# Fillers, a mean taken out of the weights, and a gate bank of its own: one transformer layer on eight cores

## The chip, the cores and the metric

The kernel runs on all eight cores of one Trainium2 chip. Each core takes 4 of the 32 sequences and computes them alone; the cores exchange nothing. The metric is device time in microseconds of the slowest core, from one launch. A measurement is the median of several executions; the profile is of one further execution.

## The reference

One layer, in float32, over x of shape (32, 512, 256):

```
x = x + attention(layernorm(x)) @ wo.T      # 16 query heads, 4 key heads of 64,
                                            # q and k RMS-normed, causal window of 128
h = layernorm(x)
gate = softmax(h @ gate_w.T)                # 8 experts
t    = einsum('nh,erh->ner', h, lora_U)     # rank 16 per expert
out  = x + h @ weight.T + einsum('ne,eor,ner->no', gate, lora_V, t) / 16
```

The three products with h share one matrix, w_ffn, of 256 rows and 392 columns: 256 of `weight`, 128 of lora_U, 8 of gate_w. The layernorm of h subtracts the row's mean and divides by the row's deviation. The division is applied late (as a scale per row, h_rstd). The subtraction can be done on h, or on w_ffn: h minus its mean, times W, is h times (W minus the mean of each of W's columns).

## The kernel before

A core works on 16 tiles of 128 tokens, four to a sequence. Everything is written out by hand: each engine has its own list of instructions, and semaphores order them. A step T of the main loop, the same on all engines, works on several tiles at once: it transposes and projects tile T, takes scores of tile T-2, probabilities of T-3, the output projection of T-4, the transposes of h of T-5, and the FFN of T-6. Three closing steps and a function `last_tiles` on each engine finish the last three tiles, called a, b and c (13, 14 and 15).

The matrix products are split: each operand is a rounded part (`_h`) and a remainder (`_l`), and `three` multiplies high by high, high by low and low by high (the lines L839, L840, L841). ScalarE makes the high parts, VectorE the remainders. For the weights that happens once, at the start: `high_weights(n)` on ScalarE, `low_weights(n)` on VectorE, where n counts the loads: 0 and 1 the first half of the q columns, 2 the k and v columns, 3 the second half of q, 4 w_ffn, 5 w_o, 6 lora_V. All loads go through SP's single queue, in the order of its program; the tiles of x are in the same queue.

For a tile, TensorE transposes the centred x (`xc`), ScalarE rounds the transposed tile to `xT_h`, VectorE writes `xT_l`, and then the projections follow. `keep_busy(n)` issues n matmuls of ident by ident whose result nobody reads; they stand in the program where TensorE would pause. The trace counts an fp32 matmul as two passes.

After the output projection VectorE adds x (`add_x`, L656: this is x1), takes statistics and centres (`centre_h`, L673); TensorE transposes hc, the parts are written, and `project_ffn` gives 392 columns in one bank of PSUM. Then the gate: `gate_max`, `gate_max_normed`, ScalarE's `gate_exp` with its sum, `gate_inverse`, `gate_share` (exponentials times the inverse), `gate_t` (t times the share); TensorE transposes that (`transpose_tg`), it is split again, `add_lora` adds three passes onto the same bank, and `add_x1` (L724) writes the row's result, which SP stores.

The end of TensorE's program, before:

```
project_ffn(b)
freed(pe, (s_htl, b))
transpose_h(c)
keep_busy(3, B_Y)
freed(pe, (s_ob, a))
project_ffn(c)
freed(pe, (s_ttl, a))
transpose_tg(b)
keep_busy(2, B_Y)
add_lora(b)
...
transpose_tg(c)
```

Of the kernel before, what the change touches and what calls it, by code (L numbers as in the profile page):

```python
# [11 lines left out]
P = 128  # L12
# [17 lines left out]
CONSTANTS = 7  # L30
# [14 lines left out]
def live(t):  # L45
    return 0 <= t < TILES
# [37 lines left out]
def layer(nc, x, w_qkv, w_o, w_ffn, w_v, norm_w, out):  # L84
    ctx = ExitStack()
    with ctx:
# [20 lines left out]
        ident, bar_later, bar_earlier = sb("ident", [P, P]), sb("bar_later", [P, P]), sb("bar_earlier", [P, P])  # L107
# [5 lines left out]
        xc, hc = sb("xc", [P, 2, DIM]), sb("hc", [P, 2, DIM])  # L113
# [17 lines left out]
        g_negmax, g_den, g_rden, gate = sb("g_negmax", [P, DEEP, 1]), sb("g_den", [P, DEEP, 1]), sb("g_rden", [P, DEEP, 1]), sb("gate", [P, DEEP, EXPERTS])  # L131
# [9 lines left out]
        B_O, B_HT, B_TGT = 4, 7, 3  # L141
# [7 lines left out]

        def ffn_of(T, begin, end):  # L150
            return ps[:, ffn_bank(T), begin:end]

        def gate_max_raw(T):
            return ffn_of(T, FFN_OUT, FFN_OUT + 1)

        def gate_exps(T):
            return ffn_of(T, FFN_OUT + EXPERTS, FFN_OUT + 2 * EXPERTS)

        s_w, s_nwl = [sem(f"weight{n}_loaded") for n in range(WEIGHT_PARTS)], sem("norm_weights_loaded")
        s_const, s_mask, s_nw = (sem(n) for n in ("constants_set", "masks_set", "norm_product_set"))  # L160
# [14 lines left out]
        s_o, s_x1, s_hst, s_hmv, s_hc, s_hve, s_hrstd, s_ht, s_hth, s_htl = (sem(n) for n in ("o_projected", "x1_done", "h_stats_done", "h_mean_done", "h_centred", "h_var_done", "h_rstd_done", "h_transposed", "hT_high", "hT_low"))  # L175
        s_ffn, s_gneg, s_gmax, s_gexp, s_grd, s_gate, s_tg, s_tt, s_tth, s_ttl, s_lv = (sem(n) for n in ("ffn_projected", "gate_raw_max_done", "gate_max_done", "gate_exp_done", "gate_rden_done", "gate_done", "t_gated", "t_transposed", "tgT_high", "tgT_low", "lora_added"))
# [31 lines left out]
        def _(sp):  # L208
# [30 lines left out]
            def step(T):  # L239
# [23 lines left out]
        def _(pool):  # L263
# [58 lines left out]
            pool.wait_ge(s_const, 4)  # L322
# [30 lines left out]
        def _(act):  # L353

            def high_weights(n):
                act.wait_ge(s_w[n], 16)
                nc.scalar.activation(WEIGHTS[n][1], plain(n), ACT.Copy, scale=1.0 / RANK if n == W_V else 1.0).then_inc(s_wh[n], 1)
# [106 lines left out]
            def gate_exp(T):  # L464
                if live(T):
                    act.wait_ge(s_gmax, done(T))
                    nc.scalar.activation(gate_exps(T), ffn_of(T, DIM + ER, FFN_OUT), ACT.Exp, bias=g_negmax[:, T % DEEP], scale=h_rstd[:, T % DEEP], accum_out=g_den[:, T % DEEP]).then_inc(s_gexp, 1)

            def high_tg(T):
                if live(T):  # L470
# [3 lines left out]
                    nc.scalar.activation(tgT_h[:, T % 2], ps[:, B_TGT, 0:P], ACT.Copy).then_inc(s_tth, 1)  # L474
# [37 lines left out]
            def last_tiles():  # L512
# [5 lines left out]
                gate_exp(b)  # L518
                high_tg(b)
                gate_exp(c)  # L520
# [7 lines left out]
        def _(dve):  # L528

            def low_weights(n):  # L530
                dve.wait_ge(s_wh[n], 1)
                nc.vector.tensor_tensor(WEIGHTS[n][2], plain(n), WEIGHTS[n][1].bitcast(F32), ALU.subtract).then_inc(s_wl[n], 1)

# [134 lines left out]
            def centre_h(T):  # L668
                if live(T):
                    dve.wait_ge(s_hmv, done(T))  # L670
                    if live(T - 2):
                        dve.wait_ge(s_ht, done(T - 2))
                    nc.vector.tensor_scalar(hc[:, T % 2], x1[:, T % DEEP], h_mv[:, T % DEEP, 0:1], None, ALU.subtract).then_inc(s_hc, 1)  # L673

# [11 lines left out]
            def gate_max(T):  # L686
                if live(T):
                    dve.wait_ge(s_ffn, done(T))
                    nc.vector.tensor_reduce(gate_max_raw(T), ffn_of(T, DIM + ER, FFN_OUT), AX.X, ALU.max, negate=True).then_inc(s_gneg, 1)
# [12 lines left out]
            def gate_share(T):  # L702
# [412 lines left out]
```

## Time and profile before

| | |
|---|---|
| median of 3 runs | 310.12 us (309.89 to 310.24) |
| the profiled execution | 310.46 us |
| span of its slowest core, core 5 | 308.7 us |
| spans of all cores | 307.2 to 308.7 us |
| TensorE busy | 297.3 us, 96% of the span |
| ScalarE, VectorE, GpSimd busy | 243.3, 214.2, 210.5 us |
| DMA | 11.62 MB, mean 38 GB/s |

The span runs from the first to the last instruction of a core; the profiled execution's time has a little more around it. Busy shares are of the span. TensorE's passes are pipelined, so the busy time of one (0.28 us for 256 columns) is longer than the step from one to the next. Granted clock is the share of full speed that the trace gives for TensorE.

### The profile page before, as it was taken

Reading aid. Unit: us, or ns where it says so; the run is one execution under the profiler, and the core shown is the slowest. Engines: PE = TensorE matmul, PEld = TensorE weight load, DVE = VectorE, ACT = ScalarE, POOL = GpSimd, SP = SyncE. Lnnn points to the kernel's source line nnn. Section 1 sums busy time; section 2 is a strip of 40 time slices with the busy share of each in tenths; the row PEclk is TensorE's granted clock in tenths of the full one; section 3 lists DMA queues with packets and bytes.
Section 4 is the critical chain, followed back from the end, with each engine's and each line's share of the span. In section 5 each row is a group of like instructions: output and inputs, shape, how many; then the busy total and the mean of one; then the engine's idle time right before and its main releaser. Section 6 shows DMA issues by size and latency. Waiting matters only on the chain.

```text
span 308.7 us, 9303 instructions; the slowest of 8 cores (307.2 to 308.7 us)
## 1 busy us (share of the span) xinstructions
PE 297.3 (96%) x2944; PEld 263.6 (85%) x2944; DVE 214.2 (69%) x1010; ACT 243.3 (79%) x840; POOL 210.5 (68%) x253
## 2 busy tenths in 40 slices
PE   6978999999999999999999999999999999989995
PEld 6956778989898989889898989889898989988984
DVE  6388767576765778587765778677665868586463
ACT  3389999888977888887987889787988789887321
POOL 5077999878869585867968585866968585846110
PEclk9999999999999999999999999999999999999999
DMA  6940100100001020100102021000101010100001
GB/s 166 293 117 8 36 1 3 38 16 23 16 1 53 0 71 3 56 14 12 44 2 70 3 87 36 28 10 3 53 1 53 3 52 3 36 1 20 19 8 45
DMA packets 11568, 11.62 MB, mean 38 GB/s; under 512 B 1664, under 2 KB 10752, under 8 KB 11520
## 3 DMA queue, kind: packets, MB, share of 16 engines
q1 hardware_dynamic: 11520, 11.03, 12.1%
q8 instruction: 25, 0.41, 0.7%
q14 instruction: 23, 0.19, 0.2%
HBM read 5.25 MB, written 2.10 MB: 24 GB/s over the span
## 4 chain that ended last, share of the span: by engine, by line
PE 86%; POOL 6%; issue 3%; DVE 3%; ACT 2%; POOLq 0%; ACTq 0%
PE ps L839 14%; PE ps L841 13%; PE ps L840 13%; PE ps L884 10%; PE ps L917 10%; PE ps L845 8%; PE ps L893 8%; PE ps L965 4%; PE ps L925 3%; PE ps L902 2%; POOL q_r L279 2%; POOL soft L310 1%; ACT soft L428 1%; DVE soft L621 1%; POOL q_raw L286 1%
## 5 line engine op out<-in xcount | busy, mean ns | idle before, releaser
L428 ACT ACTIVATE soft<-soft,neg_max 128x160 f32<-128x160 f32 (+4 forms) x256 | 102.1, 409 | 9.6 <-DVE neg_max L621 9.6
L310 POOL TENSOR_TENSOR soft<-soft,rden 128x512 f32<-128x512 f32 x64 | 66.6, 1042 | 33.3 <-DVE rden L628 33.3
L621 DVE CUSTOM_DVE_ANT_0 soft<-ps,mask_band 128x160 f32<-128x160 f32 (+4 forms) x256 | 58.6, 299 | 18.7 <-PE ps L884 18.7
L279 POOL TENSOR_TENSOR q_r<-q_ms,minus_half 128x8 f32<-128x8 f32 x32 | 52.8, 1650 | 3.7 <-DVE q_ms L604 3.6
L428 ACT ACTIVATION_READ_ACCUMULATOR soft<-soft,neg_max 128x1 f32 x256 | 50.6, 198 | 0.0
L439 ACT ACTIVATE w_plain<-ps 128x512 f32<-128x512 f32 x64 | 37.7, 597 | 11.3 <-PE ps L893 11.3
L839 PE MATMUL ps<-wqkv_h,xT_h 128*128 128x512 f32 x96 | 40.8, 425 | 1.0 <-DVE xT_l L572 1.0
L893 PE MATMUL ps<-ident,soft 128*128 128x128 f32 x256 | 38.5, 273 | 0.6 <-POOL soft L310 0.6
L884 PE MATMUL ps<-kT,qT 64*128 64x160 f32 (+4 forms) x512 | 38.1, 297 | 0.8 <-ACT kT L395 0.6
L839 PE MATMUL ps<-wo_h,yT_h 128*128 128x256 f32 x128 | 38.7, 303 | 0.0
L841 PE MATMUL ps<-wqkv_l,xT_h 128*128 128x512 f32 x96 | 37.9, 395 | 0.0
L840 PE MATMUL ps<-wqkv_h,xT_l 128*128 128x512 f32 x96 | 37.9, 395 | 0.0
L884 PEld LDWEIGHTS ps<-kT,qT 64*128 64x128 f32 x512 | 34.3, 187 | 3.8 <-issue 3.0
L841 PE MATMUL ps<-wo_l,yT_h 128*128 128x256 f32 x128 | 36.1, 282 | 0.0
L840 PE MATMUL ps<-wo_h,yT_l 128*128 128x256 f32 x128 | 35.9, 281 | 0.0
L286 POOL TENSOR_TENSOR q_raw<-q_raw,q_r 128x512 f32<-128x512 f32 x32 | 33.6, 1048 | 1.4
L604 DVE TENSOR_REDUCE q_ms<-squares 128x8 f32<-128x520 f32 x32 | 21.8, 680 | 15.9 <-ACT squares L403 15.7
L917 PEld LDWEIGHTS ps<-w_plain,v_skew 128*64 128x64 f32 x512 | 27.7, 137 | 5.2 <-issue 4.8
L893 PEld LDWEIGHTS ps<-ident,soft 128*128 128x128 f32 x256 | 29.9, 140 | 2.5 <-issue 1.5
L303 POOL TENSOR_TENSOR w_plain<-soft,rden 128x128 f32<-128x128 f32 x64 | 25.0, 401 | 10.3 <-DVE rden L628 10.2
L917 PE MATMUL ps<-w_plain,v_skew 128*64 128x128 f32 x512 | 31.5, 276 | 0.1
L411 ACT ACTIVATE q_raw<-ps 128x512 f32<-128x512 f32 x32 | 19.5, 609 | 12.3 <-PE ps L841 12.3
(99 smaller groups left out, 670.1 us busy)
## 6 DMA issues: line engine op xcount, KB each, us to landing
v_skew<-v_own SPq DMA_DIRECT2D x28, 96.0 KB, 2.2
xs<-x SPq DMA_DIRECT2D x16, 128.0 KB, 2.8
out<-ob SPq DMA_DIRECT2D x16, 128.0 KB, 1.9
w_plain<-w_qkv SPq DMA_DIRECT2D x2, 512.0 KB, 6.6
w_plain<-w_o SPq DMA_DIRECT2D x1, 1024.0 KB, 11.7
v_skew<-v_own SPq DMA_DIRECT2D x28, 32.0 KB, 1.9
w_plain<-w_qkv SPq DMA_DIRECT2D x2, 256.0 KB, 3.4
w_plain<-w_ffn SPq DMA_DIRECT2D x1, 392.0 KB, 10.6
```

The costliest lines, as they stand in the source:

```text
L279: pool.tensor_tensor(q_r[:, T % DEEP, c], q_ms[:, T % DEEP, c], minus_half[:, 0:8], ALU.pow).then_inc(s_qr[n], 1)
L286: pool.tensor_tensor(q, q, q_r[:, T % DEEP, 8 * n:8 * n + 8].unsqueeze(2).to_broadcast([P, 8, HD]), ALU.mult).then_inc(s_qn[n], 1)
L310: pool.tensor_tensor(chunk, chunk, rden[:, T % DEEP, g].unsqueeze(3).to_broadcast([P, 2, 2, P]), ALU.mult).then_inc(s_pn[g], 1)
L428: last = nc.scalar.activation(probs, probs, ACT.Exp, bias=neg_max[:, T % DEEP, g, half, i:i + 1], scale=-1.0, accum_out=den[:, T % DEEP, g ...
L439: nc.scalar.activation(pT[:, T % 2, g].rearrange("p i e q -> p (i e q)"), ps[:, B_PT[g]], ACT.Copy).then_inc(s_ps[g], 1)
L621: last = nc.vector.tensor_tensor_reduce(soft_of(T, g, half)[:, SPAN * i + begin:SPAN * (i + 1)], ps[:, B_S[g][half], 2 * P * i + begin:2 * ...
L839: nc.tensor.matmul(out, stat_h, mov_h, start=first, stop=False, skip_group_check=onto_ended)
L840: nc.tensor.matmul(out, stat_l, mov_h, start=False, stop=False, skip_group_check=onto_ended)
L841: return nc.tensor.matmul(out, stat_h, mov_l, start=False, stop=last, skip_group_check=onto_ended)
L884: last = nc.tensor.matmul(ps[:, B_S[g][half], 2 * P * i + begin:2 * P * i + SPAN], qT[rows, T % 2, p, n], kT[rows, p, keys + begin:keys + ...
L893: last = nc.tensor.transpose(ps[:, B_PT[g], at:at + P], soft_of(T, g, half)[:, QUARTER + P * i:QUARTER + P * (i + 1)], ident[:])
L917: last = nc.tensor.matmul(ps[HD * half:HD * half + HD, B_Y + n, P * p:P * p + P], v_skew[:, T % DEEP, m, cols], pT[:, T % 2, CHUNKS * p + ...
```

## The change

Five things change.

1. TensorE begins with 14 fillers and not 30; behind the first tile's transposes stand 9 and not 5. A new constant `share`, filled with 1/256, is set by GpSimd ahead of its other work, and the wait for constants counts 8.
2. h is no longer centred. Once, at the start, TensorE multiplies `share` by w_ffn (`mean_ffn_weights`, two fp32 matmuls of 392 columns), which puts each column's mean on every partition, and VectorE subtracts it (`centre_ffn_weights`). ScalarE's rounding of w_ffn waits for that. TensorE transposes x1 itself.
3. w_ffn's load stands ahead of w_o's in SP's queue.
4. `gate_share` goes; `gate_exp` writes to SBUF, and `gate_t` multiplies t by the inverse and the exponentials in one instruction.
5. In `last_tiles`, the transposes of c's h stand ahead of b's FFN projection; c's projection computes the 136 columns of t and gate first, in a bank of their own (`project_gate_first`, `gate_of`), and signals after them; both `transpose_tg` stand ahead of both `add_lora`, with one filler at two places for 3, 2, 3 and 2 at four. The lists of ScalarE and VectorE follow.

```diff
@@ SP
                 if T == 2:
+                    load_weight(4)
                     load_weight(5)
-                if T == 4:
-                    load_weight(4)
@@ GpSimd
+            pool.memset(share[:], 1.0 / DIM).then_inc(s_const, 1)
-            pool.wait_ge(s_const, 4)
+            pool.wait_ge(s_const, 5)
@@ ScalarE
             def high_weights(n):
-                act.wait_ge(s_w[n], 16)
+                if n == W_FFN:
+                    act.wait_ge(s_wc, 1)
+                else:
+                    act.wait_ge(s_w[n], 16)
...
+                gate_exp(c)
                 high_tg(b)
-                gate_exp(c)
                 high_tg(c)
@@ VectorE
+            def centre_ffn_weights():
+                dve.wait_ge(s_wmean, 1)
+                nc.vector.tensor_tensor(plain(W_FFN), plain(W_FFN), ps[:, B_O, 0:FFN_OUT].unsqueeze(1).to_broadcast([P, KC, FFN_OUT]), ALU.subtract).then_inc(s_wc, 1)
...
             def gate_t(T):
...
-                    nc.vector.tensor_tensor(tg[:, T % 2], ffn_of(T, DIM, DIM + ER).rearrange("p (e r) -> p e r", e=EXPERTS),
-                                            gate[:, T % DEEP].unsqueeze(2).to_broadcast([P, EXPERTS, RANK]), ALU.mult).then_inc(s_tg, 1)
+                    nc.vector.scalar_tensor_tensor(tg[:, T % 2], gate_of(T, DIM, DIM + ER).rearrange("p (e r) -> p e r", e=EXPERTS), g_rden[:, T % DEEP],
+                                                   g_exp[:, T % DEEP].unsqueeze(2).to_broadcast([P, EXPERTS, RANK]), ALU.mult, ALU.mult).then_inc(s_tg, 1)
...
             def step(T):
+                if T == 2:
+                    centre_ffn_weights()
                 norm_k(T - 2)
...
                 h_statistics(c)
+                add_x1(a)
                 h_mean_and_var(c)
-                centre_h(c)
+                low_h(c)
                 h_var_eps(c)
-                add_x1(a)
                 gate_max(b)
                 gate_max_normed(b)
-                low_h(c)
-                gate_inverse(b)
-                gate_share(b)
-                gate_t(b)
                 gate_max(c)
                 gate_max_normed(c)
+                gate_inverse(b)
+                gate_t(b)
+                gate_inverse(c)
+                gate_t(c)
                 low_tg(b)
-                gate_inverse(c)
-                gate_share(c)
-                gate_t(c)
+                low_tg(c)
                 add_x1(b)
-                low_tg(c)
                 add_x1(c)
@@ TensorE
+            def mean_ffn_weights():
+                pe.wait_ge(s_w[W_FFN], 16)
+                for c in range(KC):
+                    last = nc.tensor.matmul(ps[:, B_O, 0:FFN_OUT], share[:], plain(W_FFN)[:, c], start=c == 0, stop=c == KC - 1)
+                last.then_inc(s_wmean, 1)
...
             def transpose_h(T):
-                pe.wait_ge(s_hc, done(T))
-                transpose_blocks(B_HT, hc[:, T % 2], KC).then_inc(s_ht, 1)
+                pe.wait_ge(s_x1, done(T))
+                transpose_blocks(B_HT, x1[:, T % DEEP], KC).then_inc(s_ht, 1)
...
+            def project_gate_first(T):
+                pe.wait_ge(s_htl, done(T))
+                for bank, cols in ((B_GATE, slice(DIM, FFN_OUT)), (ffn_bank(T), slice(0, DIM))):
+                    for c in range(KC):
+                        last = three(ps[:, bank, cols], hT_h[:, T % 2, c], hT_l[:, T % 2, c], wffn_h[:, c, cols], wffn_l[:, c, cols], c == 0, c == KC - 1)
+                    if bank == B_GATE:
+                        last.then_inc(s_ffn, 1)
...
-            keep_busy(30)
+            keep_busy(14)
...
                 if T == 0:
-                    keep_busy(5)
+                    keep_busy(9)
```

TensorE's instructions from the start to the first projection, and those behind the second tile's transposes (xc), before:

```order
L965 MATMUL ps<-ident 128x128 x30
L845 MATMUL ps<-ident,xc 128x128 x2
L965 MATMUL ps<-ident 128x128 x5
L839 MATMUL ps<-wqkv_h,xT_h 128x512
...
L845 MATMUL ps<-ident,xc 128x128 x2
L845 MATMUL ps<-ident,q_raw 128x128 x4
```

And now:

```order
L975 MATMUL ps<-ident 128x128 x14
L840 MATMUL ps<-ident,xc 128x128 x2
L975 MATMUL ps<-ident 128x128 x9
L834 MATMUL ps<-wqkv_h,xT_h 128x512
...
L840 MATMUL ps<-ident,xc 128x128 x2
L937 MATMUL ps<-w_plain,share 128x392 x2
L840 MATMUL ps<-ident,q_raw 128x128 x4
```

The fillers moved from ahead of the first transposes to behind them, 23 in all and not 35, and the two matmuls of the means (L937) stand between the second tile's transposes and those of q.

SP's queue, the loads of step 0 to 4, before:

```order
L221 DMA w_plain<-w_qkv 128x2x512 x2
L213 DMA xs<-x 128x256
L221 DMA w_plain<-w_o 128x8x256
L213 DMA xs<-x 128x256 x2
L221 DMA w_plain<-w_ffn 128x2x392
```

And now:

```order
L224 DMA w_plain<-w_qkv 128x2x512 x2
L216 DMA xs<-x 128x256
L224 DMA w_plain<-w_ffn 128x2x392
L224 DMA w_plain<-w_o 128x8x256
L216 DMA xs<-x 128x256 x5
```

w_ffn moved ahead of w_o and two tiles of x; what stands ahead of it is as it was.

TensorE's last instructions, from b's FFN projection (wffn) on, before; wv is the product of `add_lora`:

```order
L839 MATMUL ps<-wffn_h,hT_h 128x392
...
L845 MATMUL ps<-ident,hc 128x128 x2
L965 MATMUL ps<-ident 128x128 x3
L839 MATMUL ps<-wffn_h,hT_h 128x392
...
L845 MATMUL ps<-ident,tg 128x128
L965 MATMUL ps<-ident 128x128 x2
L839 MATMUL ps<-wv_h,tgT_h 128x256
...
L965 MATMUL ps<-ident 128x128 x3
L845 MATMUL ps<-ident,tg 128x128
L965 MATMUL ps<-ident 128x128 x2
L839 MATMUL ps<-wv_h,tgT_h 128x256
```

And now:

```order
L840 MATMUL ps<-ident,x 128x128 x2
L834 MATMUL ps<-wffn_h,hT_h 128x392
...
L834 MATMUL ps<-wffn_h,hT_h 128x136
...
L834 MATMUL ps<-wffn_h,hT_h 128x256
...
L840 MATMUL ps<-ident,tg 128x128
L975 MATMUL ps<-ident 128x128
L840 MATMUL ps<-ident,tg 128x128
L834 MATMUL ps<-wv_h,tgT_h 128x256
...
L975 MATMUL ps<-ident 128x128
L834 MATMUL ps<-wv_h,tgT_h 128x256
```

c's transposes moved ahead of b's projection, c's projection is in two parts, and the second `transpose_tg` stands ahead of the first `add_lora`; ten fillers became two (three more, behind the transposes of b's h, stand in both).

## Rows read from the trace of the kernel before

**Rows 1.** The page's first line.

```profile
span 308.7 us, 9303 instructions; the slowest of 8 cores (307.2 to 308.7 us)
```

**Rows 2.** All cores: span and granted clock, cores 3 and 6.

```profile
core 3: 308.3 us, clock 1.000
...
core 6: 307.9 us, clock 1.000
```

**Rows 3.** Timeline, TensorE, core 5: start, us, engine, line, xcount, idle before.

```profile
2.35 9.82 PE L965 MATMUL ps<-ident 128*128 128x128 f32 x60 [2.35 <-POOL bar_earlier L327]
12.00 0.38 PE L845 MATMUL ps<-ident,xc 128*128 128x128 f32 x2
...
19.74 0.66 PE L845 MATMUL ps<-ident,q_raw 128*128 128x128 f32 x4 [1.73 <-POOL q_raw L286]
```

**Rows 4.** Timeline, VectorE, core 3: the first tile centred.

```profile
9.27 0.35 DVE L560 TENSOR_SCALAR xc<-xs,x_mv 128x256 f32<-128x256 f32 x1
```

**Rows 5.** Timeline, ScalarE, core 5.

```profile
9.29 1.06 ACT L357 ACTIVATE wqkv_h<-w_plain 128x1024 fp32r<-128x1024 f32 x1 [2.98 <-DMA w_plain<-w_qkv]
12.42 0.39 ACT L366 ACTIVATE xT_h<-ps 128x256 fp32r<-128x256 f32 x1 [2.08 <-PE ps L845]
...
18.73 1.92 ACT L357 ACTIVATE wo_h<-w_plain 128x2048 fp32r<-128x2048 f32 x1
...
21.82 0.60 ACT L411 ACTIVATE q_raw<-ps 128x512 f32<-128x512 f32 x1 [0.68 <-PE ps L841]
```

**Rows 6.** Timeline, ScalarE, core 3.

```profile
10.92 1.06 ACT L357 ACTIVATE wqkv_h<-w_plain 128x1024 fp32r<-128x1024 f32 x1 [3.12 <-DMA w_plain<-w_qkv]
12.14 0.38 ACT L366 ACTIVATE xT_h<-ps 128x256 fp32r<-128x256 f32 x1 [0.16 <-PE ps L845]
```

**Rows 7.** Timeline, ScalarE, core 6.

```profile
10.80 1.06 ACT L357 ACTIVATE wqkv_h<-w_plain 128x1024 fp32r<-128x1024 f32 x1 [3.23 <-DMA w_plain<-w_qkv]
11.76 0.36 ACT L366 ACTIVATE xT_h<-ps 128x256 fp32r<-128x256 f32 x1
...
18.04 1.92 ACT L357 ACTIVATE wo_h<-w_plain 128x2048 fp32r<-128x2048 f32 x1
```

**Rows 8.** Window 5.4 to 7.9, fillers (L965) alone, core 0, then core 4: busy (xpasses), PEclk.

```profile
5.40:7.90 2.50, 2.50 (x24) 1.00 0.94 246
5.40:7.90 2.50, 2.50 (x14) 1.00 0.61 176
```

**Rows 9.** SP's queue, core 6, at w_ffn.

```profile
9.62 2.10 SPq L221 DMA_DIRECT2D w_plain<-w_ffn  x1
```

**Rows 10.** DMA issues, core 6: KB, median us from issue to landing.

```profile
w_plain<-w_ffn SPq DMA_DIRECT2D x1, 392.0 KB, 9.8
```

**Rows 11.** Timeline, VectorE, core 5: after the second tile, and the split of w_ffn.

```profile
20.69 0.43 DVE L597 TENSOR_TENSOR k_n<-ps,k_r 128x256 f32<-128x256 f32 x1 [0.96 <-POOL k_r L273]
...
31.31 0.96 DVE L532 TENSOR_TENSOR wffn_l<-w_plain,wffn_h 128x784 fp32r<-128x784 f32 x1
```

**Rows 12.** Timeline, TensorE, core 5: tile 13's h.

```profile
277.34 0.41 PE L845 MATMUL ps<-ident,hc 128*128 128x128 f32 x2 [0.23 <-DVE hc L673]
```

**Rows 13.** The chain of waits, last 11 us: start, us, what.

```profile
297.96 0.44 DVE x L656
...
299.10 0.36 DVE hc L673
...
300.46 0.43 DVE hT_l L683
...
301.03 0.42 PE ps L839
301.44 0.18 PE ps L840
...
303.75 0.67 PE ps L965 x6
...
305.88 0.48 DVE ob L724
```

More of the change, by code:

```diff
@@ L29 @@
 MASKED, HIGHEST = 1e30, 3e38
-CONSTANTS = 7
+CONSTANTS = 8
 WEIGHT_PARTS = KC + 5
@@ L105, in layer @@
         nw, qk_w = sb("nw", [P, 2]), sb("qk_w", [P, 1])
-        ident, bar_later, bar_earlier = sb("ident", [P, P]), sb("bar_later", [P, P]), sb("bar_earlier", [P, P])
+        ident, bar_later, bar_earlier, share = (sb(n, [P, P]) for n in ("ident", "bar_later", "bar_earlier", "share"))
         mask_band = sb("mask_band", [P, SPAN])
@@ L130, in layer @@
         hT_h, hT_l = (sb(n, [P, 2, KC, P], F32R) for n in ("hT_h", "hT_l"))
-        g_negmax, g_den, g_rden, gate = sb("g_negmax", [P, DEEP, 1]), sb("g_den", [P, DEEP, 1]), sb("g_rden", [P, DEEP, 1]), sb("gate", [P, DEEP, EXPERTS])
+        g_negmax, g_den, g_rden, g_exp = sb("g_negmax", [P, DEEP, 1]), sb("g_den", [P, DEEP, 1]), sb("g_rden", [P, DEEP, 1]), sb("g_exp", [P, DEEP, EXPERTS])
         tg = sb("tg", [P, 2, EXPERTS, RANK])
@@ L140, in layer @@
         B_PT = (3, 4, 5, 1)
-        B_O, B_HT, B_TGT = 4, 7, 3
+        B_O, B_HT, B_TGT, B_GATE = 4, 7, 3, 1
         B_Y = 0
@@ L148, in ffn_bank, with tgt_bank, gate_of @@
             return 5 if T == TILES - 2 else 6
+        def tgt_bank(T):
+            return 2 if T == TILES - 1 else B_TGT
         def ffn_of(T, begin, end):
             return ps[:, ffn_bank(T), begin:end]
+        def gate_of(T, begin, end):
+            return ps[:, B_GATE if T == TILES - 1 else ffn_bank(T), begin:end]
         def gate_max_raw(T):
-            return ffn_of(T, FFN_OUT, FFN_OUT + 1)
-        def gate_exps(T):
-            return ffn_of(T, FFN_OUT + EXPERTS, FFN_OUT + 2 * EXPERTS)
+            return gate_of(T, FFN_OUT, FFN_OUT + 1)
         s_w, s_nwl = [sem(f"weight{n}_loaded") for n in range(WEIGHT_PARTS)], sem("norm_weights_loaded")
-        s_const, s_mask, s_nw = (sem(n) for n in ("constants_set", "masks_set", "norm_product_set"))
+        s_const, s_mask, s_nw, s_wmean, s_wc = (sem(n) for n in ("constants_set", "masks_set", "norm_product_set", "ffn_means_done", "ffn_centred"))
         s_wh, s_wl = ([sem(f"weight{n}_{what}") for n in range(WEIGHT_PARTS)] for what in ("high", "low"))
@@ L473, in high_tg @@
                         act.wait_ge(s_lv, done(T - 2))
-                    nc.scalar.activation(tgT_h[:, T % 2], ps[:, B_TGT, 0:P], ACT.Copy).then_inc(s_tth, 1)
+                    nc.scalar.activation(tgT_h[:, T % 2], ps[:, tgt_bank(T), 0:P], ACT.Copy).then_inc(s_tth, 1)
             def step(T):
@@ L688, in gate_max @@
                     dve.wait_ge(s_ffn, done(T))
[L689 removed]
+                    nc.vector.tensor_reduce(gate_max_raw(T), gate_of(T, DIM + ER, FFN_OUT), AX.X, ALU.max, negate=True).then_inc(s_gneg, 1)
             def gate_max_normed(T):
@@ L980, in last_tiles @@
                 add_lora(a)
+                freed(pe, (s_htl, b))
+                transpose_h(c)
                 freed(pe, (s_ps[2], c))
                 project_ffn(b)
-                freed(pe, (s_htl, b))
-                transpose_h(c)
-                keep_busy(3, B_Y)
                 freed(pe, (s_ob, a))
-                project_ffn(c)
+                project_gate_first(c)
                 freed(pe, (s_ttl, a))
                 transpose_tg(b)
-                keep_busy(2, B_Y)
+                keep_busy(1, B_Y)
+                transpose_tg(c)
                 add_lora(b)
-                keep_busy(3, B_Y)
-                freed(pe, (s_ttl, b))
-                transpose_tg(c)
-                keep_busy(2, B_Y)
+                keep_busy(1, B_Y)
                 add_lora(c)
             pe.wait_ge(s_const, CONSTANTS)
-            keep_busy(30)
+            keep_busy(14)
             def step(T):
@@ L1021, in step @@
                     freed(pe, (s_ps[1], T - 3), (s_x1, T - 5), (s_mm[3], T - 3))
+                    if T == 2:
+                        pe.wait_ge(s_wc, 1)
                     scores(T - 2, 3)
@@ L1038, in step @@
                     transpose_x(T)
+                if T == 1:
+                    mean_ffn_weights()
                 if live(T - 3):
```

28 lines of the change are left out of this document (7 added, 21 removed).

## The prediction, made before the run

> **What bounds the kernel now.** I read the spans of the cores first, then the start and the end of each engine's timeline, then the chain of waits. The profiled execution took 310.46 us, its slowest core, core 5, 308.7 [rows 1]; the other 1.8 us lie outside the span. In the middle TensorE hardly pauses, so I looked for time where it fills or waits: the first 20 us and the last 11.
>
> At the start TensorE runs 30 fillers, 60 passes from 2.35 on core 5, and only then the two transposes of the first tile, at 12.00 [rows 3]. ScalarE waited 2.08 us for them before it could round the tile (xT_h at 12.42) [rows 5]. But this wait differs by core. On core 3 it is 0.16 us [rows 6], on core 6 there is none: there ScalarE came late itself, as its copy of the second Q weights started at 10.80, when their load had landed, and xT_h followed at 11.76 [rows 7]. The rest of the program is a constant after that: span less start of xT_h is 308.7 - 12.42 = 296.3 on core 5, 308.3 - 12.14 = 296.2 on core 3, 307.9 - 11.76 = 296.1 on core 6 [rows 1, 2, 5 to 7]. So the kernel's time is the latest xT_h among eight cores, plus 296.2.
>
> Why the fillers end at other times: in the same 2.5 us core 0 ran 24 passes, core 4 only 14 [rows 8], though both show a granted clock of 1.00. A full-rate pass takes 0.67 / 6 = 0.11 us [rows 13], so core 0 was at the 2.4 GHz level and core 4 still at 1.2 for most of it. The last core to leave the lower level sets the time now.
>
> At the end the chain of waits alternates between engines: x1 at 297.96, its centring at 299.10, hT_l at 300.46, the last FFN projection at 301.03, then the two last tiles' gates one after the other with six filler passes on the chain itself, and the last sum at 305.88 [rows 13].
>
> **The start.** Fourteen fillers are 28 passes; all at half rate (0.22 us) they end at 2.35 + 6.2 = 8.6, a memset later for the eighth constant. Core 3's tile is centred at 9.27 + 0.35 = 9.62 [rows 4], so fillers no longer stand before the transposes. Nine fillers behind them, 18 passes, are 2.0 us at full rate and end at about 11.9, under the rounding and its remainder. What then ends last is ScalarE's copy of the second Q weights: it is queued ahead of xT_h, and its load lies ahead of the moved ones in SP's queue, so it lands as before. On core 6 nothing changes. On core 3 xT_h moves by the wait of 0.16 and the 0.10 by which core 6 overlaps the two copies (10.80 + 1.06 against 11.76), to 11.88: span 308.04. On core 5 it could start at 10.3, two us earlier, but core 5 is no longer the slowest. So the term is 308.7 - 308.04 = **0.65 us**, not the 2.1 that core 5's row suggests.
>
> **The loads.** w_ffn (392 KB) now goes ahead of w_o (1 MB). On core 6 w_ffn landed at 9.62 + 9.8 = 19.4 [rows 9, 10], with w_o and two x tiles ahead; in the new order w_o lands when both weights are in, so at the latest 19.4, and about 0.8 less for the two x tiles (an estimate: 256 of the some 2,300 KB that landed since 10.80). ScalarE wants w_o at 18.04 there [rows 7], so it waits 0.6, at most 1.4. Queued behind are the copies of q that release TensorE; ahead of the next one ScalarE had 0.68 us to spare [rows 5]. I cost it at nothing, at most 0.7; without that cover it would be the whole 0.6 to 1.4. Core 6 then ends at 307.9 to 308.6: the upper end is what takes the start's gain away.
>
> **The centred weights.** Two new fp32 matmuls of 392 columns stand before the transposes of q, two passes each as the fillers have. A pass costs at least the 0.18 of an FFN pass of that width and at most a filler pass scaled by columns, 0.11 x 392 / 128 = 0.34 [rows 13]: 0.7 to 1.4 us; I take 1.4, since the operands are fp32 as the fillers' are. TensorE stands idle 1.73 us in that place, waiting for GpSimd [rows 3]. Hidden; uncovered it would be all of 1.4. They make TensorE wait for w_ffn, with everything of tile 1 behind; it moves to where w_o stood and is smaller, so I expect no wait. VectorE's subtraction is 128 x 784 like the split of w_ffn, 0.96 us, in front of k_n, where VectorE idled 0.96 [rows 11]: hidden to about 0.1.
>
> **The tiles between.** Per tile VectorE loses the centring of h and the small gate product; TensorE's work is the same. Of its waits only one is for the centring, 0.23 us at 277.34 [rows 12]; x1 has long been there. Term **0.2 us**; nothing else, because VectorE isn't waited for.
>
> **The end.** x1 of the last tile is there at 297.96 + 0.44 = 298.40; the centring ended at 299.46 [rows 13]. The transposes can go 1.06 earlier, with the hand-over of 0.14 (hT_l's end at 300.89 to the projection at 301.03) unchanged. VectorE must first do statistics (0.70, from 298.40 to 299.10) and a sum of tile 13 (0.48) before the remainder hT_l: 299.58 instead of 299.40, 0.18 lost. Tile 14's projection fills TensorE meanwhile: 0.24 + 6 x 0.18 is 1.3 behind transposes at 298.54. So the last projection starts **0.9 us** earlier, at about 300.1.
>
> From its start to the end were 306.36 - 301.03 = 5.33 us. First, the gate's columns come alone, six passes of 136 columns. At the filler price for 128, 0.67 us, against six of 392 at 1.08: 0.4 less. The bounds: 0.062 each by columns (0.37), or 0.22, the whole fp32 price of 128 columns (1.33, that is 0.25 more than before). I take the filler's pass, the nearest in width. Second, of the six filler passes on the chain, 0.67 us, at most one filler, 0.22, remains: 0.45 less. Both tiles' chains now run side by side. Sum of the end **1.75 us**, with the bounds 1.1 to 2.05.
>
> **The sum.** 0.65 + 0.2 + 1.75 = 2.6; 310.46 - 2.6 = 307.86. The median of the runs shown, 310.12, lies 0.34 under the profiled time; the core that set it will no longer do so, and I take half of that: **307.7 us**.
>
> **The clock, weighed.** On core 5 TensorE paused 1.73 us, and the six passes behind ended by ScalarE's start at 21.82 [rows 3, 5]: (21.82 - 20.4) / 6 = 0.24 us for 512 columns, so no fall. The Trainium skill, page TensorE: Matmul & The Clock Gate, section Why this matters for your kernels, asks for continuous work to reach the full clock and warns of gaps between bursts; by that rule fewer fillers with a pause behind them could cost the higher level, and the sum would be that of the second rival. The trace agrees with its first half: core 4 was still at half rate between 5.4 and 7.9 [rows 8].
>
> **Rivals.**
> - *The end alone* (0.17): w_o's load holds ScalarE on core 6 by the full 0.7 and takes the start's gain: 307.7 + 0.65 = 308.3.
> - *The clock* (0.09): on a core like core 0, at full rate by 5.4, the 14 fillers end near 6.9 (14 passes of 0.22, 14 of 0.11), and a late tile comes at 9.62; if the level falls in that pause, 18 filler passes at 0.22 end at 9.62 + 0.4 + 4.0 = 14.0, where the projection would start at 12.8: 1.2 lost, up to 2.1 if the first projections are slow too. 308.9 to 309.8. Against it: the pause above, though shorter.
> - *Early loads on all cores* (0.06): xT_h at 10.3 everywhere, as the weights on core 5 allow (9.29 + 1.06), 1.6 before 11.88: 306.1.
> - *Slower* (0.04): w_o is delivered late. Each us past 18.04 + 0.68 = 18.7 on the slowest core delays everything. To undo 2.6 us and lose the 0.2% (0.6 us) that a measurement of this kernel can tell from no change, it would have to land past 21.9; with 22.5, 311.3. Against it: loads land in the order of issue and the bytes are the same.
> - *It does nothing* (0.03): gate passes at 0.22 and a late load, 309.5 or more.
> - *My forecast* (0.61): 307.2 to 308.2.
>
> The range is **306.6 to 308.9**: the lower end from the end's 2.05 and part of the early loads, the upper from the load's 0.7 together with gate passes of 0.22; it leaves out part of the early loads, most of the clock case and the last two. Faster 0.92, within 0.2% 0.04, slower 0.04.
>
> **What would show it.** On every core xT_h right behind the copy of the Q weights; ScalarE's w_o copy at 18 to 19 on the slowest; the mean's passes inside the pause before q's transposes; no wait for h's centring; the last projection near 299.5 on the new time axis (300.1 - 0.65), and from there 4.5 us to the last sum. I am wrong if fillers behind the transposes run at 0.22 us on some core, if xT_h lags the copy, or if the gate passes take more than 0.18.

## The result, and the profile after

Against four runs of the kernel before (median 310.18 us) the changed kernel's median is **306.79 us** (306.66 to 307.43, four runs), a ratio of 0.9893, 95% interval 0.9881 to 0.9906: 3.4 us faster. 307.7 was forecast, 306.6 to 308.9 as the range; the result lies 0.2 above its lower end. Runs in which a whole die was disturbed (its cores at a lower clock and some per cent slower) are left out of every median in this document. The profiled execution took 306.73 us; its slowest core is now core 7, and all its cores end within 1.4 us:

```profile
span 304.9 us, 9199 instructions; the slowest of 8 cores (303.5 to 304.9 us)
```

```profile
core 4: 304.8 us, clock 1.000
...
core 7: 304.9 us, clock 0.999
```

The span fell by 308.7 - 304.9 = 3.8 us from [rows 1]. The start first, TensorE on core 7, where [rows 3] had 60 passes and the transposes at 12.00:

```profile
2.49 5.83 PE L975 MATMUL ps<-ident 128*128 128x128 f32 x28 [2.49 <-POOL bar_earlier L330]
9.36 0.44 PE L840 MATMUL ps<-ident,xc 128*128 128x128 f32 x2 [1.03 <-DVE xc L572]
9.63 2.17 PE L975 MATMUL ps<-ident 128*128 128x128 f32 x18
11.82 0.50 PE L834 MATMUL ps<-wqkv_h,xT_h 128*128 128x512 f32 x1
...
16.40 1.48 PE L937 MATMUL ps<-w_plain,share 128*128 128x392 f32 x4
18.25 0.66 PE L840 MATMUL ps<-ident,q_raw 128*128 128x128 f32 x4 [0.36 <-POOL q_raw L288]
```

The fillers end 1.03 us ahead of the first transposes. The first projection (L834) starts at 11.82; on core 5 before it was 13.32. The mean's four passes take 1.48 us inside the pause of 1.73 of [rows 3], of which 0.36 is left. ScalarE on the same core, beside [rows 5]:

```profile
9.98 1.06 ACT L363 ACTIVATE wqkv_h<-w_plain 128x1024 fp32r<-128x1024 f32 x1 [2.81 <-DMA w_plain<-w_qkv]
10.94 0.37 ACT L372 ACTIVATE xT_h<-ps 128x256 fp32r<-128x256 f32 x1
...
18.18 1.92 ACT L363 ACTIVATE wo_h<-w_plain 128x2048 fp32r<-128x2048 f32 x1 [0.77 <-DMA w_plain<-w_o]
```

xT_h stands right behind the copy of the second Q weights, and the copy of w_o now waits for its load. The end, TensorE, with the last sum on VectorE (before: 301.03 to 305.88 in [rows 13]):

```profile
296.66 0.41 PE L840 MATMUL ps<-ident,x 128*128 128x128 f32 x2 [0.26 <-DVE x L668]
...
298.09 0.30 PE L834 MATMUL ps<-wffn_h,hT_h 128*128 128x136 f32 x1
...
298.79 0.33 PE L834 MATMUL ps<-wffn_h,hT_h 128*128 128x256 f32 x1
...
299.98 0.30 PE L840 MATMUL ps<-ident,tg 128*128 128x128 f32 x1 [0.27 <-DVE tg L712]
...
300.48 0.33 PE L840 MATMUL ps<-ident,tg 128*128 128x128 f32 x1
...
301.58 0.36 PE L834 MATMUL ps<-wv_h,tgT_h 128*128 128x256 f32 x1
```

```profile
301.64 1.06 DVE L724 SCALAR_TENSOR_TENSOR ob<-ps,h_rstd,x 128x256 f32<-128x256 f32 x2 [0.20 <-PE ps L836]
```

The gate's six passes (136 columns) run from 298.09 to 298.79, 0.12 us each. The two tiles' transposes of tg are 0.50 apart; before they were 2.08 apart, with the first tile's product and fillers between (core 5):

```profile
302.18 0.27 PE L845 MATMUL ps<-ident,tg 128*128 128x128 f32 x1
...
304.26 0.27 PE L845 MATMUL ps<-ident,tg 128*128 128x128 f32 x1
```

On every core the span less the start of its first projection was 295.22 to 295.35 before; now it is 292.80 to 292.97 wherever ScalarE waited at most 0.70 for w_o (1.62 on core 4: 293.41). That number is used below as "the rest of the program".

### The profile page after: what moved, and what is told of

Read it like the earlier page. It is cut to its first block, busy times and chain, and to the rows that moved or that the text cites. A ratio compares the mean times of both kernels' runs of the same rounds, so it can differ in the third digit from the quotient of the medians.

```text
span 304.9 us, 9199 instructions; the slowest of 8 cores (303.5 to 304.9 us)
## 1 busy us (share of the span) xinstructions
PE 294.2 (96%) x2914; PEld 259.6 (85%) x2914; DVE 204.0 (67%) x979; ACT 243.8 (80%) x840; POOL 211.0 (69%) x254
## 4 chain that ended last, share of the span: by engine, by line
PE 85%; POOL 5%; issue 2%; DMA 2%; DVE 2%; ACT 1%; SPq 1%; POOLq 0%; ACTq 0%
PE ps L834 15%; PE ps L836 13%; PE ps L835 13%; PE ps L879 11%; PE ps L912 10%; PE ps L888 9%; PE ps L840 8%; PE ps L920 3%; PE ps L897 2%; DMA w_plain<-w_qkv 2%; POOL q_r L281 2%; POOL soft L312 1%; POOL q_raw L288 1%; DVE soft L633 1%; POOL k_r L275 1%
## 5 line engine op out<-in xcount | busy, mean ns | idle before, releaser
L834 PE MATMUL ps<-wqkv_h,xT_h 128*128 128x512 f32 x96 | 40.9, 426 | 1.1 <-DVE xT_l L584 1.1
L834 PE MATMUL ps<-wo_h,yT_h 128*128 128x256 f32 x128 | 38.7, 303 | 0.0
L658 DVE COPY w_plain<-ps 128x512 f32<-128x512 f32 x16 | 11.1, 692 | 25.9 <-PE ps L897 25.9
```

The lines of the kernel that those rows point to most:

```text
L834: nc.tensor.matmul(out, stat_h, mov_h, start=first, stop=False, skip_group_check=onto_ended)
```

## The experiments

The experiments ran on four chips (e1 to e4 on one, e5 to e8 on the next, e9 and e10, e11 and e12), with the kernel before beside each (medians of 310.24 to 310.38). "Clock loss" is a run with one core (sometimes more) whose mean granted clock lies below 0.996, where all others have 0.998 to 1.000; "without" is the median of the runs without one.

| kernel | median, us | ratio to before, interval | clock loss | without |
|---|---|---|---|---|
| changed (the result) | 306.79 | 0.9893 [0.9881, 0.9906] | 0 of 4 | 306.79 |
| e1 fillers 30 and 5 | 308.14 | 0.9931 [0.9918, 0.9944] | 0 of 4 | 308.14 |
| e2 no centring | 306.92 | 0.9891 [0.9876, 0.9905] | 1 of 5 | 306.80 |
| e3 gate not first | 307.68 | 0.9923 [0.9908, 0.9938] | 1 of 6 | 307.62 |
| e4 serial order at the end | 309.77 | 0.9988 [0.9974, 1.0001] | 5 of 11 | 309.33 |
| e5 changed again | 307.87 | 0.9920 [0.9901, 0.9939] | 3 of 6 | 307.15 |
| e6 fillers 20 and 6 | 308.98 | 0.9934 [0.9909, 0.9958] | 4 of 7 | 306.98 |
| e7 fillers 8 and 9 | 309.17 | 0.9964 [0.9952, 0.9976] | 5 of 5 | none |
| e8 w_v last | 307.26 | 0.9913 [0.9897, 0.9928] | 2 of 6 | 307.12 |
| e9 w_o in halves | 307.07 | 0.9913 [0.9895, 0.9931] | 2 of 5 | 307.01 |
| e10 halves, 20 and 6 | 307.41 | 0.9907 [0.9894, 0.9919] | 0 of 4 | 307.41 |
| e11 e10, xT_h before the copy | 306.41 | 0.9878 [0.9861, 0.9894] | 0 of 4 | 306.41 |
| e12 changed, third time | 307.35 | 0.9908 [0.9893, 0.9923] | 1 of 4 | 307.31 |

In 48 runs of the kernel before on these chips there is no clock loss.

**e1, the fillers back.**

```
-            keep_busy(14)
+            keep_busy(30)
...
-                    keep_busy(9)
+                    keep_busy(5)
```

> The changed kernel with the fillers of before: 30 ahead of the first transposes, 5 behind. My theory: the first tile's transposes wait for the fillers again, so the start sets the time as before, and what the changed kernel gained there (its first projection began 1.50 us earlier in the profile) is given back, while no wait for w_o shows: 308.0 to 308.4 us, 1.2 to 1.6 above the changed kernel. Rival A, what the prediction said: the start is worth 0.65, so 307.3 to 307.6. Rival B, the 1.50 came from loads that happened to land early and not from the fillers: 306.5 to 307.1. The landings of the second Q weights on all cores are read beside it.

308.14, so the theory held: 1.3 us above e2 without a clock loss on the same chip. On its slowest core, core 3, the Q weights' copy was early, and the fillers alone set the start:

```profile
2.49 9.80 PE L975 MATMUL ps<-ident 128*128 128x128 f32 x60 [2.49 <-POOL bar_earlier L330]
12.13 0.38 PE L840 MATMUL ps<-ident,xc 128*128 128x128 f32 x2
...
13.44 0.50 PE L834 MATMUL ps<-wqkv_h,xT_h 128*128 128x512 f32 x1
```

```profile
8.64 1.06 ACT L363 ACTIVATE wqkv_h<-w_plain 128x1024 fp32r<-128x1024 f32 x1 [1.98 <-DMA w_plain<-w_qkv]
12.54 0.38 ACT L372 ACTIVATE xT_h<-ps 128x256 fp32r<-128x256 f32 x1 [2.85 <-PE ps L840]
```

**e2, no mean, no subtraction.** It leaves out the subtraction of h's mean altogether, and w_ffn's load stands behind w_o's again.

```
                 if T == 2:
+                    load_weight(5)
+                if T == 4:
                     load_weight(4)
-                    load_weight(5)
...
-                if T == 2:
-                    centre_ffn_weights()
...
-                if T == 1:
-                    mean_ffn_weights()
```

> The changed kernel without the mean and the subtraction on the FFN's weights, and with their load back behind w_o; the mean of h is then subtracted nowhere. My theory: both edits are hidden and only the wait for w_o (0.27 us on the slowest core of the profile) goes away: 306.4 to 306.8 us, at most 0.4 below the changed kernel. Rival: the two matmuls (1.48 us) or the subtraction (0.96 us) hold up the first tiles, and without them it takes 305.0 to 305.9.

306.80 without clock loss. The rest of the program is 292.81 to 292.95 on all cores, the same as with both edits: the two matmuls and the subtraction are hidden to 0.1 us.

**e3, the gate with the other columns.**

```
-            return ps[:, B_GATE if T == TILES - 1 else ffn_bank(T), begin:end]
+            return ps[:, ffn_bank(T), begin:end]
...
-                project_gate_first(c)
+                project_ffn(c)
```

> The changed kernel with the last tile's gate columns back in its FFN bank and projected with the others. My theory: the gate's chain of the last tile starts about 0.4 us later (six passes of 392 columns end 0.4 behind six of 136) and all of it shows at the end: 307.1 to 307.3 us. Rival: the other tile's chain or the 256 columns end last, the bank is worth nothing, and it stays at 306.6 to 306.9.

307.62 without the clock loss, 0.3 above the theory's range. The rest of the program is 293.21 to 293.30 (one core that waited 0.74 for w_o: 293.48): the bank is worth 0.4 us, as the theory had it. The remaining 0.4 of the median must then lie ahead of the first projections: the slowest spans of these runs, 305.5 to 306.1, less 293.25 put them at 12.3 to 12.9, against 11.82 in the result. What delayed them in these runs no trace shows. Its profiled run had a clock loss on core 3, whose transposes came late. TensorE there, then the granted clock (the column behind POOL's busy time; 0.50 is the level of 1.2 GHz):

```profile
10.42 0.69 PE L840 MATMUL ps<-ident,xc 128*128 128x128 f32 x2 [2.49 <-DVE xc L572]
10.90 3.49 PE L975 MATMUL ps<-ident 128*128 128x128 f32 x18
14.14 0.48 PE L834 MATMUL ps<-wqkv_h,xT_h 128*128 128x512 f32 x1
```

```profile
10.00:11.00 1.00, 0.58 (x3) 0.58 (x4) 0.35 (x1) 0.15 (x1) 0.00 (x0) 0.62 1.05 349
11.00:12.00 1.00, 1.00 (x7) 1.00 (x7) 0.00 (x0) 1.00 (x2) 0.00 (x0) 0.50 1.13 341
12.00:13.00 1.00, 1.00 (x6) 1.00 (x6) 0.79 (x3) 0.49 (x2) 0.00 (x0) 0.50 1.00 257
```

TensorE paused 2.49 us, the 18 fillers ran at half rate, and the first projection came 2.33 us behind xT_h instead of 0.88. e2's profile has the same on its core 6, after a pause of 2.08.

**e4, TensorE's order of before at the end.** Only the lines of TensorE below go back; the lists of ScalarE and VectorE, and the place of b's FFN projection right ahead of c's, stay as changed.

```
-                keep_busy(1, B_Y)
-                transpose_tg(c)
+                keep_busy(2, B_Y)
                 add_lora(b)
-                keep_busy(1, B_Y)
+                keep_busy(3, B_Y)
+                transpose_tg(c)
+                keep_busy(2, B_Y)
                 add_lora(c)
```

> The changed kernel with the order at the end as before: tg of tile 14, two fillers, its product, three fillers, then tg of the last tile, two fillers, its product. My theory: the two tiles' last steps stand one behind the other again; it costs the fillers' 0.67 and the steps that now lie beside each other, 0.45 to 1.4 us, that is 307.2 to 308.2. Rival: the chains on the other engines set the end whichever order TensorE has, 306.6 to 307.0.

The rest of the program is 294.32 to 294.45 where w_o was in time, 1.5 more: on core 7 the second transpose of tg is 2.11 behind the first, though VectorE had its input ready at 301.09.

```profile
300.67 0.30 PE L840 MATMUL ps<-ident,tg 128*128 128x128 f32 x1 [0.30 <-DVE tg L712]
...
302.78 0.27 PE L840 MATMUL ps<-ident,tg 128*128 128x128 f32 x1
```

```profile
300.74 0.35 DVE L712 SCALAR_TENSOR_TENSOR tg<-ps,g_rden,g_exp 128x128 f32<-128x128 f32 x1
```

So in the span the cost is just over the theory's upper figure of 1.4; the time, 309.33 even without the clock losses, lies far outside its 307.2 to 308.2. It rose by 0.8 more than the span: between time and slowest span lie 2.0 to 2.95 us here, and 1.7 to 2.0 in all other kernels of the table. What takes these 0.8 us outside the cores' instructions the traces do not show; it stays open.

**e5 and e12, the changed kernel again, on two chips.**

> The changed kernel itself, for comparison on this chip. In three kernels that share its start (14 fillers ahead, 9 behind) a core now and then showed TensorE paused 2.1 to 2.5 us between the first fillers and the transposes, then a granted clock of 0.50 until about 13.7 and a first projection 2.3 us behind xT_h instead of 0.88; such a run was 1.5 to 2 us longer. My theory: the pause costs the clock where the first tile lands late, so the changed kernel has it too, in a run or two of ten: median 306.7 to 307.1, the longest of its runs 308 to 309. Rival: it belongs to those three kernels or to their chip, and all runs lie at 306.6 to 307.5.

Three of six runs lost the clock, more than the run or two of ten that I expected, so it is in the changed kernel too. But the profiled one lost it elsewhere than I had expected. Core 3, ScalarE, TensorE, and the granted clock:

```profile
19.26 1.92 ACT L363 ACTIVATE wo_h<-w_plain 128x2048 fp32r<-128x2048 f32 x1 [2.08 <-DMA w_plain<-w_o]
```

```profile
22.69 0.66 PE L840 MATMUL ps<-ident,q_raw 128*128 128x128 f32 x4 [0.94 <-ACT squares L409]
...
24.86 2.26 PE L879 MATMUL ps<-kT,qT 64*128 64x32 f32 x24 [0.87 <-ACT qT L426]
27.06 0.79 PE L834 MATMUL ps<-wqkv_h,xT_h 128*128 128x512 f32 x1
```

```profile
24.00:25.00 1.00, 0.14 (x3) 0.17 (x4) 0.87 (x8) 1.00 (x3) 1.00 (x1) 1.00 0.06 16
25.00:26.00 1.00, 1.00 (x16) 1.00 (x18) 0.44 (x7) 1.00 (x6) 0.92 (x2) 0.76 0.02 8
26.00:30.00 4.00, 4.00 (x24) 3.34 (x22) 2.29 (x23) 2.34 (x14) 1.29 (x2) 0.63 0.00 0
```

ScalarE waited 2.08 us for w_o, TensorE then paused twice, 0.94 and 0.87, and from about 25.5 on it ran at half rate for some 3 us. The rest of the program was 295.47 instead of 292.8. Not all of this is the clock: on core 6 of e8 ScalarE waited 1.96, TensorE paused 0.81 and 1.18 in the same places and kept the clock, and the rest of the program was 1.2 longer than on the cores of e8 that did not wait. By that, about half of e5's 2.7 is the wait itself. So the traces show the clock fall in two places: behind the pause ahead of the first transposes, and behind the pauses that follow a late w_o. Neither pause always does it: in e5's profile core 7 waited 1.35 for w_o and kept the clock, in e4's a core that waited 1.13 and paused 0.96 lost it; a pause of 2.15 ahead of the transposes passed on one core of e9. That the late w_o causes the second fall is argued from two cores (e4, e5); no run makes w_o late on purpose.

> The changed kernel itself once more, on this chip, as the measure for the other run of this call. My theory (two pauses that take the clock on one core in some runs): the shortest run 306.6 to 307.1, and one to three of the runs 1 to 2 us above it with one core at a mean clock of 0.995 or less. Rival: the long runs belonged to one chip, and all lie within 0.6.

On e12's chip one of four runs was long. All 14 runs of the changed kernel together have a median of 307.27, and of 307.17 without the four with a clock loss.

**e6 and e7, other numbers of fillers.**

```
-            keep_busy(14)
+            keep_busy(20)
...
-                    keep_busy(9)
+                    keep_busy(6)
```

> The changed kernel with 20 fillers ahead of the first transposes and 6 behind instead of 14 and 9. TensorE then works until 9.0 to 9.8 and the pause before the transposes is at most 1.2 us. My theory (the pause costs the clock, the latest copy of the second Q weights sets the start): the median stays within 0.3 of the changed kernel, the long runs go away (none over 307.6), and no core shows a first projection over 1.4 us behind xT_h. Rival A, the pause is not the cause: long runs remain. Rival B, the fillers end too late and hold up the slowest core: 307.3 to 307.8 in every run.

In e7 only the first number changes:

```
-            keep_busy(14)
+            keep_busy(8)
```

> The changed kernel with 8 fillers ahead of the first transposes instead of 14. They are 16 passes and end at about 6.0 at half rate, before most cores have reached the full one (5.4 to 8.2 in the traces), and TensorE then pauses 2.4 to 4.4 us. My theory: on most cores the 9 fillers behind run at 0.22 us, the first projection starts 2 us late and the first passes may be slow too: 308.5 to 310.5 us. Rival, the clock is not lost by a pause, or the half rate is over by then: 306.6 to 307.3.

e7 went as the theory had it: TensorE paused 2.25 to 3.67 us on all cores, and the profile shows the clock fall to the lower level on seven of the eight. On core 1 no fall is on record: its fillers take 0.21 to 0.22 us a pass ahead of the pause too, so it had not yet reached the higher level. Core 7, the slowest:

```profile
9.55 0.69 PE L840 MATMUL ps<-ident,xc 128*128 128x128 f32 x2 [3.67 <-DVE xc L572]
10.03 4.05 PE L975 MATMUL ps<-ident 128*128 128x128 f32 x18
13.73 0.77 PE L834 MATMUL ps<-wqkv_h,xT_h 128*128 128x512 f32 x1
```

e6 went as rival A had it: four of seven runs were long, although the pause is at most 0.76 in its profile. The late w_o could explain that, since more fillers don't touch it (ScalarE waited for w_o up to 1.52 in that profile). But no long run of e6 was profiled, and their cores' mean clock, 0.988 to 0.989, lies below the 0.994 of the profiled losses in e2 to e5, so they lost more; e10 tests the explanation.

**e8, w_v last.**

```
                 if T == 0:
-                    load_weight(6)
                     load_weight(1)
...
                     load_weight(5)
+                    load_weight(6)
```

> The changed kernel with the load of w_v (128 KB) moved from the first place in SP's queue to behind w_o, and its rounding and remainder moved to tiles 1 and 2. Everything behind it in the queue should land earlier by the 0.4 to 0.6 us that 128 KB take at the 200 to 300 GB/s of this stretch. My theory: the start is set by the landing of the second Q weights (copy, then xT_h, then the first projection 0.88 behind), so the slowest first projection comes 0.4 earlier: 306.3 to 306.6 us, or 0.3 to 0.5 below the changed kernel on the same chip. Rival: the bytes ahead do not matter, since the first loads wait for their start and not for each other: no change within 0.15; or the moved rounding holds up tile 1 or 2: 0.3 to 1.0 above.

The gain in time did not come: 307.12 without clock losses, against 307.15 for e5 on the same chip. The rest of the program rose to 293.15 to 293.4 on the cores that did not wait: the moved rounding cost 0.4. Whether the start gained is open. An equal time with a rest 0.4 longer would mean starts about 0.4 earlier, as the theory had it; in the one profile the first two weights did land earlier, but the latest second Q weights at 9.97, within the 9.83 to 10.53 of the other three profiles on this chip.

**e9 and e10, w_o in two halves.**

```
-                    load_weight(5)
+                    load_o_weights(1, s_wo)
+                    load_o_weights(0, s_w[W_O])
...
                 if T == 1:
-                    high_weights(5)
+                    high_o_weights(1, s_wo)
                 store_qT(T - 1, 0)
...
+                if T == 1:
+                    high_o_weights(0, s_w[W_O])
                 copy_q(T, 0)
```

> The changed kernel with w_o loaded and rounded in two halves: the first copy stands where the whole one stood, the second behind the store of qT, where ScalarE idled 0.69 us when w_o came in time. In the traces of the kernels with w_ffn ahead of w_o, ScalarE waited up to 2.08 us for w_o; two cores that did so showed TensorE pauses of 0.9 us each behind it and a granted clock of 0.50 for some microseconds after 24, and lay 1.8 and 2.6 us above the others' span less first projection. My theory (two ways to lose the clock: the pause ahead of the first transposes, and the wait for w_o): the first half lands 1.5 to 2 us before the whole, no core waits for it over 0.3, the second way is gone and the first is left: the median 306.6 to 307.2, at most one run in three long, and those through a first projection over 2 us behind xT_h. Rival: the second copy (0.96) stands in the path and costs 0.3 to 0.9 in every run, 307.1 to 307.8, or long runs stay as frequent, three of six.

> The halves of w_o together with 20 fillers ahead of the first transposes and 6 behind, so that both pauses are gone. My theory: no run with a core below a mean clock of 0.996, every run within 0.6 of the shortest, 306.5 to 307.1; that would be the shortest of all versions in the median. Rival: some third thing takes the clock now and then and one run in three stays over 308.

In the profiles of both no core waited for w_o, and the second copy costs nothing (rest of the program 292.81 to 292.98). ScalarE, e9, core 1:

```profile
17.77 1.07 ACT L373 ACTIVATE wo_h<-w_plain 128x1024 fp32r<-128x1024 f32 x1
19.50 0.60 ACT L436 ACTIVATE qT<-ps 128x512 f32<-128x512 f32 x1 [0.66 <-PE ps L852]
19.99 1.05 ACT L373 ACTIVATE wo_h<-w_plain 128x1024 fp32r<-128x1024 f32 x1
```

e9 still lost the clock in two of five runs, so the halves alone did not lower the count; with w_o in time the pause ahead of the transposes is left for that, up to 2.15 in the profile, though no profile shows one of these runs. With both pauses shortened (the first is at most 1.12 in the profile), e10's four runs lie within 0.2 us, none with a clock loss; with e11, eight of eight. The changed kernel too had four of four without one in the result, so eight runs make it likely and do not prove it. e10's median, 307.41, was above its forecast and not the shortest: on its slowest core the copy held the start.

```profile
10.91 1.06 ACT L368 ACTIVATE wqkv_h<-w_plain 128x1024 fp32r<-128x1024 f32 x1 [3.02 <-DMA w_plain<-w_qkv]
11.87 0.37 ACT L382 ACTIVATE xT_h<-ps 128x256 fp32r<-128x256 f32 x1
```

**e11, xT_h ahead of the copy.** On top of e10:

```
-                    high_weights(3)
                 high_x(T)
+                if T == 0:
+                    high_weights(3)
```

> The kernel with w_o in halves and 20 and 6 fillers, with ScalarE's copy of the second Q weights behind xT_h instead of ahead of it. On the slowest core of the profile of that kernel the first projection started at 12.75, because the copy held xT_h until 11.87. My theory: without it the first projection starts at about 11.3, but the second Q projection now waits for its weights (copy 10.91 to 11.97, remainder to 13.1) and the K and V projection for its own (copy from 12.84, remainder to 15.1, where it starts at 15.64 now), so only 0.5 of the 1.4 us comes through: 306.8 to 307.1 us. Rival A, the copy alone is the bound: 305.9 to 306.2. Rival B, the pauses between the projections cost the clock, or the slowest core's weights are later still: 307.3 or more, or single runs over 308.

306.41 (306.27 to 306.87), better than expected and faster than the changed kernel on the same chip (307.35, 307.22 to 308.08; the two do not overlap) and than the kernel before. On the slowest cores of its profile the first projection starts at 11.2 to 11.4, where e10 had 12.75. The three projections of the first tile no longer follow each other at once, each waits a little for its own weights; core 7:

```profile
11.23 0.47 PE L847 MATMUL ps<-wqkv_h,xT_h 128*128 128x512 f32 x1
...
13.01 0.47 PE L847 MATMUL ps<-wqkv_h,xT_h 128*128 128x512 f32 x1
...
14.67 0.47 PE L847 MATMUL ps<-wqkv_h,xT_h 128*128 128x512 f32 x1
```

## Why the prediction was right, and where its sizes were off

The direction and the two places held: the start and the end. The terms forecast made 2.6 us, the span lost 3.8 (from slowest core to slowest core):

| term | forecast | measured |
|---|---|---|
| the start | 0.65 | 1.50 |
| wait for w_o | 0, at most -0.7 | -0.27 |
| mean and subtraction of w_ffn | 0 | 0 |
| tile 13's h | 0.2 | 0.43 |
| tile 13's tg | 0 | 0.21 |
| the end | 1.75 | 1.79 |
| the last store | 0 | 0.09 |
| sum | 2.6 | 3.75 |

**The start** is the term that was mis-sized. Its mechanism was right: xT_h stands right behind the copy of the Q weights, and e1 shows that the fillers were what the start waited for before (308.14; 1.3 us come back). But I took the latest copy in one profile (10.80 and 10.92 on two cores [rows 6, 7]) for that of every execution. In the 13 profiles since, the latest copy on any core started between 9.85 and 10.91, with 10.55 in the middle, and in the result's at 9.98. In e12 it started at 10.64 and the slowest first projection at 12.48, which makes the term 13.32 - 12.48 = 0.84: there the forecast would have been nearly right. So about 0.6 of the 1.50 is the luck of that execution's landings.

**Tile 13's h** was worth 0.43, not the 0.2 that the column of idle time had suggested. TensorE's transposes of h came 0.82 behind the start of the four passes ahead of them before (core 5; the transposes at 277.34 [rows 12]), 0.44 now (core 7):

```profile
276.52 0.60 PE L893 MATMUL ps<-ident,soft 128*128 128x128 f32 x4
```

```profile
275.29 0.60 PE L888 MATMUL ps<-ident,soft 128*128 128x128 f32 x4
275.73 0.38 PE L840 MATMUL ps<-ident,x 128*128 128x128 f32 x2
```

An idle time is counted from the modelled end of the pass ahead, 277.12 before, and a pass that waits for nothing starts before that end: 275.73 now, against 275.29 + 0.60 = 275.89. So the idle 0.23 of [rows 12] stood for a loss of 0.38, and for 0.43 with the steps behind. The centring itself was slow there, 1.06 us against 0.35 for the last tile on the same shape [rows 13], beside a GpSimd product (before, core 5):

```profile
276.14 1.06 DVE L673 TENSOR_SCALAR hc<-x,h_mv 128x256 f32<-128x256 f32 x1
```

```profile
276.01 1.04 POOL L310 TENSOR_TENSOR soft<-soft,rden 128x512 f32<-128x512 f32 x1 [3.85 <-DVE rden L628]
```

The Trainium skill, page SBUF — State Buffer, section Who interferes with whom, says that a VectorE instruction that uses the pair of ports shared with GpSimd is held until a GpSimd instruction that began ahead of it is done; the trace fits that: the product began 0.13 ahead, and the centring ended 0.15 behind it. The 0.21 at tile 13's tg I had put at nothing: the small gate product is gone, so tg is ready earlier.

**The end** came out at 1.79 with its parts off against each other: the head 1.07 for 0.9 (VectorE reached hT_l 1.43 behind the start of x1, where I had counted 1.62), the rest 0.72 for 0.85. The gate's columns are worth 0.4 by e3, as forecast from a filler's price. That leaves 0.3 for the removed fillers and the new order together, where I had charged 0.45 to the fillers alone. e4 does not split these two: it puts the old order into a kernel in which both tiles' tg are ready almost together (300.52 and 301.09 there), and from its last projection to its last sum's end it takes 6.13 us, more than the 5.33 of before. Of its 1.5, the six filler passes ahead of the second transposes take 0.67 (302.11 to 302.78). That the remainder comes from two round trips over ScalarE and VectorE, one behind the other, is how I read its rows; no run separates it.

**Hidden, as forecast:** the mean and the subtraction: the rest of the program is the same without them in e2. The mean's passes took 1.48 us, a little over the 1.4 that I had as the upper bound, and still fitted into the pause. VectorE's lighter load between the tiles was not tested by itself; by the sum it brought nothing beyond the 0.43 and 0.21 of tile 13.

**The rivals.** *The clock* (0.09) was not the result, but its mechanism is real: in e2, e3 and e7 the clock falls where the first tile comes late after few fillers, and e7 brings it about in every run. 4 of 14 runs of the changed kernel lay at 308.1 to 308.9, a little under the 308.9 to 309.8 that the rival gave; the one of them that was profiled had lost the clock behind w_o, the other three can't be told apart. What I had against it, that TensorE had kept the clock through 1.73 us, only says that 1.73 was not enough there: 2.08 and 2.49 were elsewhere. The Trainium skill, page TensorE: Matmul & The Clock Gate, section Why this matters for your kernels, warns of idle gaps between bursts of matmuls; the traces agree that such a gap can cost the higher level (2.08 and 2.49 us), though one of 2.15 did not. *The late w_o* (the rivals with 0.17 and 0.04) is the other half: I had at most 1.4 for ScalarE's wait, 0 to 0.7 for its cost, and no way from it to the clock. The waits reached 1.62 in the result's profile (core 4, which lost 0.5) and 2.08 in e5 (core 3, which lost 2.7). On the core that set the result's time the cost was 0.27. My 0.8 for the two x tiles is also too small by its own figures: 256 of 2,300 KB in the 8.6 us from 10.8 to 19.4 are 0.95. *Early loads* (0.06) happened in part: that is what lifted the start.

## What to carry to other kernels

A start that is set by a landing must be costed from its spread over executions, not from one profile: the latest copy on any core here moved by 1.1 us. Let fillers last until about the work that they wait for: a pause that is free in one trace can cost the clock in the next execution, so look at every run's granted clock by core, and not only at the median. When one chain at the end is shortened, look again at the order of the last two tiles' steps: with the old order of TensorE this kernel's span was 1.5 us longer (e4).

## What the runs showed of the hardware

- Around pauses of TensorE of 2.08 (e2) and 2.49 us (e3) the granted clock fell to 0.50 (1.2 GHz) and stayed there for some 3 us; with one of 2.15 (e9) it did not. It also fell on one core behind pauses of 0.94 and 0.87 with 1.3 us of work between (e5) and on one behind a single pause of 0.96 (e4), and did not behind 0.81 and 1.18 (e8).
- At the start the passes run at half rate (0.22 us) up to 5.4 to 8.5, by core, while the granted clock reads 1.00; so they do on core 1 of e7, whose 18 later fillers took 4.05 us. The clock column alone doesn't show the lower level there.
- e4, whose instructions differ from the changed kernel's only at the end, spends 0.8 us more outside the cores' spans; why is open.
